# All four pieces of the first wqkv asked for behind the first x tile, the fourth in a place of its own

## The chip, the cores and the metric

The kernel runs on one Trainium2 chip, on all 8 of its cores. Two cores share one sequence of the batch; no core sends anything to another. The time is the device time of the slowest core, in microseconds (us), as the median of several runs. A core has five engines that each work through a queue of their own in order: TensorE (PE, with its weight loads PEld), VectorE (DVE), ScalarE (ACT), GpSimd (POOL) and SyncE (SP), which here only issues transfers (DMAs). They wait for one another through semaphores.

## The reference

```python
x = L0_attn_x                                                      # 4 x 1024 x 256
x = x + 0.5 * ffn(_layernorm(x), wqkv, ..., w1, b1, w2, b2)        # called ffn1 below
x = x + attn(_layernorm(x), Wq, Wk, Wv, Wo, q_norm_w, k_norm_w)    # causal attention, 16 heads
x = x + 0.5 * ffn(_layernorm(x), wqkv, ..., w1, b1, w2, b2)        # ffn2, the same weights

def _layer(x, wqkv, qs, ksc, wo, lg, lb, w1, b1, w2, b2):          # each ffn is two of these
    h = shift_token(x)
    q, k, v = jnp.split(h @ wqkv, 3, axis=-1)                      # 256 -> 3 x 512, 8 heads of 64
    q, k = rotary_xpos(l2norm(q) * qs, l2norm(k) * ksc)
    x = x + local_attention(q, k, v) @ wo                          # window of 128
    h = layernorm(shift_token(x)) * lg + lb
    a, g = jnp.split(h @ w1 + b1, 2, axis=-1)                      # 256 -> 2 x 682
    return x + (a * gelu(g)) @ w2 + b2
```

## The kernel before

A core works on up to 8 tiles of 128 tokens. The program has three parts: ffn1 (two layers, 16 tile steps), the causal attention, and ffn2 (two layers, 11 tile steps). The function `local_block` writes ffn1 and ffn2. For each part `whole_plan` gives every stage of every tile a time from a table (`SCHEDULES`), sorts them, and each engine's queue is written in that order. Nothing is reordered on the chip.

Every float32 product is made of three products of float32r halves, so each weight is split once it has landed. The weights of a layer come in 13 pieces (`PIECES`): four of wqkv (384 KB each), two of wo, four of w1, three of w2. A piece passes three stations. SP asks for it (stage WD, `load_piece`) into one of three places of the buffer `staged`, place n % 3. ACT copies it into the high half (stage WS, L949). DVE subtracts to get the low half (WS, L1091) and counts `piece_split`. Piece n may be asked for once piece n - 3 is split, so piece 3, the fourth of wqkv, waits for piece 0. The projection of the first tile (A1, `qkv`, L721 to L723 on PE) waits until all four pieces of wqkv are split.

In ffn1 the x tiles must also be brought in and normalised. SP issues x tile 0, three DMAs of masks (`prelude.load`, L199 to L201), and x tiles 1 to 7 (L625) before the first weights. Stage X takes the statistics on DVE (L1081, L1083) and the root on POOL; stage XN (L1086, DVE) normalises the tile. Stage H transposes a tile on PE (L847), ACT rounds it (L935), DVE takes the rest (L1052). POOL scales the rotary table `rot` (stage RS, L1239) and sets two buffers once (stage SET: a memset of qB, L1230, and a cast into kB, L1231). After A1, the squares (ACT), their sums (DVE) and the roots and products (stage AN, POOL, L1262 to L1273) lead to the transposes of q and k (A2, L729).

The buffer `room` (four rows of 512, 8 KB a partition) holds the two rotary products `by_cos` and `by_sin`. DVE first writes it in stage A1.

The eight small DMAs of `load_tables` (the norm's gains and the biases, element by element) are asked for behind the fourth piece of wqkv. They are first needed in stage E2, far later.

At the start of ffn2 the same code runs while the attention's last tiles are worked on. Its stages of ACT and DVE lie in the queues ahead of the attention's last M stage: ACT L1906, L1935 and L1942 and DVE L2093, which put the row maxima into qT. The scores on PE (L1700) wait for these.

## Time and profile before

| | us |
|---|---|
| median of 3 runs | 1106.1 (1105.71 to 1107.55) |
| the profiled execution | 1114.63 |
| span of its slowest core, core 2 | 1112.8 |
| spans of its 8 cores | 1095.2 to 1112.8 |
| PE busy on core 2 | 888.2 (80%) |
| DVE / ACT / POOL busy on core 2 | 654.8 / 545.3 / 444.4 |

Times in the rows count from the start of the core's span. A row of the timeline gives the start, the time taken, the engine, the line, the operation with what it writes and reads, the count of instructions merged into it, and in brackets the idle time of the engine before it with what ended that. SPq rows are issues of DMAs, not their landing.

### The profile page before, as it was taken

The page shows a single profiled execution, that of the slowest core. Times are in us where ns is not written, and L with a number is a line of the kernel's source. Part 1 is how long each engine was busy: PE and PEld are TensorE (multiplying, and loading weights), DVE is VectorE, ACT ScalarE, POOL GpSimd, SP SyncE. Part 2 cuts the span into 40 slices and gives each one's busy share as a digit, 9 for nine tenths or more (in the row PEclk, how much of TensorE's full clock was granted, in tenths as well). Part 3 has the DMA queues.
Part 4 walks back from the last instruction along what each step waited for, and adds up shares of the span by engine and source line. Part 5 has one row for each costly group of instructions (what it writes and reads, how often), then busy time and mean ns, then how long its engine had stood idle before and what let it go on. Part 6 is the DMA issues. An engine that isn't in the chain of part 4 may idle for free. (4 is left out here: it accounts for less than half of the span.)

```text
span 1112.8 us, 16787 instructions; the slowest of 8 cores (1095.2 to 1112.8 us)
## 1 busy us (share of the span) xinstructions
PE 888.2 (80%) x5841; PEld 745.3 (67%) x5841; DVE 654.8 (59%) x1832; ACT 545.3 (49%) x986; POOL 444.4 (40%) x585
## 2 busy tenths in 40 slices
PE   1479987988988888667888897995588886788996
PEld 1368886978777888656555554554467785667996
DVE  4777746566767653677888774124776425666342
ACT  2454654556565654324365756652464533454442
POOL 4766643645546522534212000026743124754121
PEclk9768877899999999968689998996798977777787
DMA  7220001000020012001000014000111200100000
GB/s 157 64 54 8 8 8 54 8 8 8 12 63 14 3 39 61 5 1 48 1 1 1 2 33 86 1 1 1 30 47 39 52 11 12 48 20 4 5 11 20
DMA packets 46980, 29.18 MB, mean 26 GB/s; under 512 B 29854, under 2 KB 42288, under 8 KB 46896
## 3 DMA queue, kind: packets, MB, share of 16 engines
q1 hardware_dynamic: 46896, 28.10, 9.9%
q8 instruction: 48, 0.79, 0.3%
q14 instruction: 36, 0.29, 0.1%
HBM read 25.73 MB, written 0.66 MB: 24 GB/s over the span
## 5 line engine op out<-in xcount | busy, mean ns | idle before, releaser
L1295 POOL TENSOR_TENSOR ffn_actT_lo<-ffn_act,ffn_actT_hi 128x256 fp32r<-128x256 f32 (+1 forms) x84 | 57.8, 694 | 148.9 <-ACT ffn_actT_hi L1038 148.3
L721 PE MATMUL ffn_work_ps<-ffn_hnT_hi,ffn_w_hi 128*128 128x256 f32 (+1 forms) x336 | 101.3, 302 | 12.6 <-DVE ffn_kA L1052 5.3
L989 ACT ACTIVATE ffn_probs<-ffn_st_ps 128x512 f32<-128x512 f32 (+1 forms) x108 | 59.6, 558 | 101.6 <-PE ffn_st_ps L775 100.8
L2062 DVE CUSTOM_DVE_ANT_0 attn_s_ps<-attn_s_ps,attn_rough_mask 128x512 f32<-128x512 f32 (+3 forms) x160 | 91.3, 629 | 17.4 <-PE attn_s_ps L1717 17.3
L723 PE MATMUL ffn_work_ps<-ffn_hnT_hi,ffn_w_lo 128*128 128x256 f32 (+1 forms) x336 | 98.9, 295 | 0.0
L722 PE MATMUL ffn_work_ps<-ffn_hnT_lo,ffn_w_hi 128*128 128x256 f32 (+1 forms) x336 | 98.7, 294 | 0.0
L721 PE MATMUL ffn_work_ps<-ffn_wqkv_hi,ffn_hT_hi 128*128 128x512 f32 x160 | 77.5, 485 | 22.0 <-DVE ffn_hT_lo L1052 15.0
L1264 POOL TENSOR_TENSOR ffn_inv<-ffn_inv,minus_half 128x8 f32<-128x8 f32 x53 | 89.7, 1692 | 4.4
L1700 PE MATMUL attn_st_ps<-attn_qT,attn_kT 128*128 128x256 f32 x288 | 77.8, 354 | 12.7 <-ACT attn_qT L1942 7.3
L1190 DVE SCALAR_TENSOR_TENSOR ffn_act<-ffn_work_ps,ffn_b,ffn_act 128x256 f32<-128x256 f32 (+1 forms) x84 | 38.7, 463 | 76.7 <-PE ffn_work_ps L723 49.3
L789 PE MATMUL ffn_o_ps<-ffn_v,ffn_probs 128*128 128x65 f32 x416 | 83.3, 292 | 0.0
L774 PE MATMUL ffn_st_ps<-ffn_qA,ffn_kA 128*128 128x256 f32 (+1 forms) x216 | 83.2, 386 | 0.0
L750 PE MATMUL ffn_s_ps<-ffn_kA,ffn_qA 128*128 128x256 f32 (+1 forms) x208 | 51.0, 330 | 39.6 <-DVE ffn_top L1142 35.7
L1700 PEld LDWEIGHTS attn_st_ps<-attn_qT,attn_kT 128*128 128x128 f32 x288 | 53.7, 207 | 36.9 <-ACT attn_probs L1897 17.0
L1142 DVE CUSTOM_DVE_ANT_0 ffn_s_ps<-ffn_s_ps,band 128x256 f32<-128x256 f32 (+1 forms) x176 | 69.0, 433 | 15.4 <-PE ffn_s_ps L750 15.2
L1283 POOL CAST ffn_kB<-ffn_kA 64x512 fp32r<-64x512 f32 x54 | 32.8, 607 | 108.9 <-ACT ffn_kA L935 108.9
L721 PEld LDWEIGHTS ffn_work_ps<-ffn_hnT_hi,ffn_w_hi 128*128 128x128 f32 x336 | 65.1, 194 | 16.2 <-DVE ffn_kA L1052 6.2
L787 PE MATMUL ffn_o_ps<-ffn_v,ffn_probs 128*128 128x65 f32 x368 | 75.2, 289 | 0.0
L1897 ACT ACTIVATE attn_probs<-attn_st_ps 128x512 f32<-128x512 f32 x96 | 55.2, 596 | 35.9 <-PE attn_st_ps L1709 23.0
L722 PE MATMUL ffn_work_ps<-ffn_wqkv_lo,ffn_hT_hi 128*128 128x512 f32 x160 | 71.8, 449 | 0.0
L723 PE MATMUL ffn_work_ps<-ffn_wqkv_hi,ffn_hT_lo 128*128 128x512 f32 x160 | 70.7, 442 | 0.0
L772 PE MATMUL ffn_st_ps<-band_bf,ident_bf 128*128 128x256 bf16 (+1 forms) x192 | 57.7, 300 | 14.8 <-ACT ffn_qB L997 8.7
(210 smaller groups left out, 2731.0 us busy)
## 6 DMA issues: line engine op xcount, KB each, us to landing
ffn_staged<-in_L_ffn_wqkv SPq DMA_DIRECT2D x16, 384.0 KB, 5.7
ffn_staged<-in_L_ffn_w SPq DMA_DIRECT2D x16, 341.0 KB, 3.7
ffn_rot<-in_rope_local SPq DMA_DIRECT2D x27, 128.0 KB, 4.1
ffn_staged<-in_L_ffn_wo SPq DMA_DIRECT2D x8, 256.0 KB, 4.8
ffn_x_shift<-x_tile SPq DMA_DIRECT2D x26, 63.5 KB
ffn_staged<-in_L_ffn_w SPq DMA_DIRECT2D x4, 384.0 KB, 3.5
x_tile<-in_L_attn_x SPq DMA_DIRECT2D x8, 128.0 KB, 4.0
ffn_staged<-in_L_ffn_w SPq DMA_DIRECT2D x4, 256.0 KB, 4.7
```

The lines of the kernel that those rows point to most:

```text
L721: eng.matmul(out, ahi, bhi, start=(k == 0), stop=False)
L722: eng.matmul(out, ahi, blo, start=False, stop=False)
L723: last = eng.matmul(out, alo, bhi, start=False, stop=(k == len(parts) - 1))
L774: eng.matmul(out3, kA[:, h, a, :], queries(qA, h), start=False, stop=False)
L787: eng.matmul(out[:, m, :], probs[:, (j - 1) % 2, h, P:2 * P], v1[:, of_v(j - 1), h, :], start=True, stop=False)
L789: last = eng.matmul(out[:, m, :], probs[:, j % 2, h, 0:P], v1[:, of_v(j), h, :], start=starts(j), stop=True)
L989: eng.activation(probs[:, n % 2, h:h2 + 1:h2 - h, mine], st.of(use)[:, :, mine], ACT.Exp).then_inc(st.freed(use), 1)
L1142: last = eng.tensor_tensor_reduce(rough, rough, band[:, keys], 1.0, MASKED, ALU.add, ALU.max, top[:, n % 2, h:h + 1])
L1264: chain.step(eng.tensor_tensor(inv[:, n % 2, mine], inv[:, n % 2, mine], c["minus_half"][:, mine], ALU.pow))
L1295: eng.tensor_tensor(actT_lo[0:rows, m, 0:width], act[0:rows, m % 2, 0:width], actT_hi[0:rows, m, 0:width].bitcast(F32), ALU.subtract)\
L1700: last = eng.matmul(bank[:, m * PT:(m + 1) * PT], kT[:, h // 2, j * P:(j + 1) * P], qT[:, h // 2, h % 2, n % 2, :], start=True, stop=not m ...
L2062: last = eng.tensor_tensor_reduce(keys, keys, mask, 1.0, MASKED, ALU.add, ALU.max, to)
```

## The change

It concerns both calls of `local_block`. Piece 3 (`ALONE`) gets a place of its own, inside `room`, and waits for nothing. The other pieces take turns in the three places of `staged`, so pieces 4, 5 and 6 now wait for pieces 0, 1 and 2, one piece earlier than before; from piece 7 on it is n - 3 as before. SP issues x tile 0, the masks, all four pieces of wqkv, the scales and the rotary table of tile 0, and then x tiles 1 to 7. The tables follow the rotary table of tile 1. In ffn1, stage XN of tile 1 is moved later by half a turn.

```diff
+    ALONE = 3
+    def slot_turn(n):
+        return n - (n > ALONE)
+    def piece_before(n):
+        turn = slot_turn(n) - SLOTS
+        return None if n == ALONE or turn < 0 else turn + (turn >= ALONE)
...
-            room_of = staged[:, piece % SLOTS, :]
+            room_of = (room[:, :, :, :].rearrange("p a g n -> p (a g n)")[:, 0:SLOT] if piece == ALONE
+                       else staged[:, slot_turn(piece) % SLOTS, :])
...
-                for n in of_layer_0 if x_0 is not None else []:
-                    load_x(n)
-                    if n == 0 and prelude:
+                waiting = of_layer_0 if x_0 is not None else []
+                if waiting:
+                    load_x(waiting[0])
+                    if prelude:
                         prelude.load(sp)
...
-                    if at == SLOTS:
-
+                    if at == ALONE + 1:
                         load_scales()
                     if stage == "WD":
-                        if n >= SLOTS:
-
-                            sp.wait_ge(piece_split, splits + n - SLOTS + 1)
+                        held = piece_before(n)
+                        if held is not None:
+                            sp.wait_ge(piece_split, splits + held + 1)
                         load_piece(n)
-                        if n == 2 * KD - 1:
-                            load_tables()
...
+                        if n == 0:
+                            for m in waiting[1:]:
+                                load_x(m)
+                        if n == 1:
+                            load_tables()
...
         "moved": [
-],
+            (0.500, "XN", 1)],
```

SP at the start of ffn1, before. The names are the destination and the DRAM input; `x7` counts equal rows in a run, and `ffn_b` is the biases.

```order
L625 DMA x_tile<-in_L_attn_x 128x256
L199 DMA band_edge<-in_edge_mask 128x256
L200 DMA ffn_act<-in_edge_mask 128x256
L201 DMA edge_keep<-in_edge_keep 128x1
L625 DMA x_tile<-in_L_attn_x 128x256 x7
L641 DMA ffn_staged<-in_L_ffn_wqkv 128x768 x3
L641 DMA ffn_qk_scale<-in_L_ffn_q_scale 128x2x64
L641 DMA ffn_qk_scale<-in_L_ffn_k_scale 128x2x64
L641 DMA ffn_rot<-in_rope_local 128x4x64
L641 DMA ffn_staged<-in_L_ffn_wqkv 128x768
L641 DMA ffn_lng<-in_L_ffn_ln_g 128x4x1
L641 DMA ffn_lnb<-in_L_ffn_ln_b 128x4x1
```

The same place now (the lines count 18 to 20 higher in the changed file):

```order
L642 DMA x_tile<-in_L_attn_x 128x256
L199 DMA band_edge<-in_edge_mask 128x256
L200 DMA ffn_act<-in_edge_mask 128x256
L201 DMA edge_keep<-in_edge_keep 128x1
L659 DMA ffn_staged<-in_L_ffn_wqkv 128x768 x3
L659 DMA ffn_room<-in_L_ffn_wqkv 128x768
L659 DMA ffn_qk_scale<-in_L_ffn_q_scale 128x2x64
L659 DMA ffn_qk_scale<-in_L_ffn_k_scale 128x2x64
L659 DMA ffn_rot<-in_rope_local 128x4x64
L642 DMA x_tile<-in_L_attn_x 128x256 x7
L659 DMA ffn_staged<-in_L_ffn_wo 128x2x256 x2
L659 DMA ffn_staged<-in_L_ffn_w 128x682 x3
```

The seven later x tiles have moved behind seven other DMAs, and the fourth piece stands in a row with the first three.

DVE at the start of ffn1, before. L1081 and L1083 are the statistics of tiles 0 and 1, L1086 their normalising, L1052 the low half of tile 0.

```order
L1081 BN_STATS ffn_x_bn<-x_tile 128x6
L1083 BN_AGGR ffn_x_mv<-ffn_x_bn 128x2
L1086 TENSOR_SCALAR x_tile<-x_tile,ffn_x_mv,ffn_x_rstd 128x256
L1081 BN_STATS ffn_x_bn<-x_tile 128x6
L1083 BN_AGGR ffn_x_mv<-ffn_x_bn 128x2
L1091 TENSOR_TENSOR ffn_wqkv_lo<-ffn_staged,ffn_wqkv_hi 128x768 x4
L1086 TENSOR_SCALAR x_tile<-x_tile,ffn_x_mv,ffn_x_rstd 128x256
L1052 TENSOR_TENSOR ffn_hT_lo<-ffn_work_ps,ffn_hT_hi 128x256
L1091 TENSOR_TENSOR ffn_wo_lo<-ffn_staged,ffn_wo_hi 128x512 x2
```

And now:

```order
L1101 BN_STATS ffn_x_bn<-x_tile 128x6
L1103 BN_AGGR ffn_x_mv<-ffn_x_bn 128x2
L1106 TENSOR_SCALAR x_tile<-x_tile,ffn_x_mv,ffn_x_rstd 128x256
L1101 BN_STATS ffn_x_bn<-x_tile 128x6
L1103 BN_AGGR ffn_x_mv<-ffn_x_bn 128x2
L1111 TENSOR_TENSOR ffn_wqkv_lo<-ffn_staged,ffn_wqkv_hi 128x768 x3
L1111 TENSOR_TENSOR ffn_wqkv_lo<-ffn_room,ffn_wqkv_hi 128x768
L1072 TENSOR_TENSOR ffn_hT_lo<-ffn_work_ps,ffn_hT_hi 128x256
L1106 TENSOR_SCALAR x_tile<-x_tile,ffn_x_mv,ffn_x_rstd 128x256
L1111 TENSOR_TENSOR ffn_wo_lo<-ffn_staged,ffn_wo_hi 128x512 x2
```

The normalising of tile 1 has moved behind the low half of tile 0. The statistics of tile 1 still stand ahead of all four splits.

SP at the start of ffn2, before:

```order
L641 DMA ffn_staged<-in_L_ffn_wqkv 128x768 x3
L641 DMA ffn_qk_scale<-in_L_ffn_q_scale 128x2x64
L641 DMA ffn_qk_scale<-in_L_ffn_k_scale 128x2x64
L641 DMA ffn_staged<-in_L_ffn_wqkv 128x768
L641 DMA ffn_lng<-in_L_ffn_ln_g 128x4x1
```

And now:

```order
L659 DMA ffn_staged<-in_L_ffn_wqkv 128x768 x3
L659 DMA ffn_room<-in_L_ffn_wqkv 128x768
L659 DMA ffn_qk_scale<-in_L_ffn_q_scale 128x2x64
L659 DMA ffn_qk_scale<-in_L_ffn_k_scale 128x2x64
L659 DMA ffn_staged<-in_L_ffn_wo 128x2x256 x2
```

Here too the fourth piece has moved up into a row with the first three, ahead of the first wait for a split.

## Rows read from the trace of the kernel before

**Rows 1.** The view of the cores: span and mean granted clock.

```profile
core 2: 1112.8 us, clock 0.860
core 4: 1095.2 us, clock 0.897
```

**Rows 2.** Timeline of SP's issues on core 2, start of ffn1.

```profile
2.59 3.29 SPq L625 DMA_DIRECT2D x_tile<-in_L_attn_x  x7
5.92 1.39 SPq L641 DMA_DIRECT2D ffn_staged<-in_L_ffn_wqkv  x3
...
14.13 0.34 SPq L641 DMA_DIRECT2D ffn_staged<-in_L_ffn_wqkv  x1
...
15.54 4.11 SPq L641 DMA_DIRECT2D ffn_b<-in_L_ffn_b  x6
```

**Rows 3.** Timeline of the other engines, core 2, start of ffn1.

```profile
5.42 0.40 POOL L223 CAST band_edge_T<-ffn_act 128x256 bf16<-128x256 f32 x1 [1.90 <-DMA edge_keep<-in_edge_keep]
...
7.16 0.42 DVE L1081 BATCH_NORM_STATS2 ffn_x_bn<-x_tile 128x6 f32<-128x256 f32 x1
...
7.62 0.18 DVE L1083 BATCH_NORM_AGGREGATE ffn_x_mv<-ffn_x_bn 128x2 f32<-128x6 f32 x1
...
12.27 0.84 ACT L949 ACTIVATE ffn_wqkv_hi<-ffn_staged 128x768 fp32r<-128x768 f32 x1 [10.26 <-DMA ffn_staged<-in_L_ffn_wqkv]
...
15.53 1.10 POOL L1239 TENSOR_TENSOR ffn_rot<-ffn_rot,ffn_qk_scale 128x128 f32<-128x128 f32 x1 [6.76 <-DMA ffn_rot<-in_rope_local]
...
18.15 0.84 ACT L949 ACTIVATE ffn_wqkv_hi<-ffn_staged 128x768 fp32r<-128x768 f32 x1 [2.82 <-DMA ffn_staged<-in_L_ffn_wqkv]
...
19.75 2.84 POOL L1231 CAST ffn_kB<-ident 128x3072 fp32r<-128x3072 f32 x1
19.90 2.83 DVE L1086 TENSOR_SCALAR x_tile<-x_tile,ffn_x_mv,ffn_x_rstd 128x256 f32<-128x256 f32 x1
...
23.21 0.77 PE L721 MATMUL ffn_work_ps<-ffn_wqkv_hi,ffn_hT_hi 128*128 128x512 f32 x1 [15.01 <-DVE ffn_hT_lo L1052]
...
38.09 0.77 ACT L949 ACTIVATE ffn_w_hi<-ffn_staged 128x682 fp32r<-128x682 f32 x1 [6.03 <-DMA ffn_staged<-in_L_ffn_w]
...
39.44 1.94 PE L729 MATMUL ffn_work_ps<-ident,ffn_qk_tok 128*128 128x128 f32 x8 [9.98 <-POOL ffn_qk_tok L1273]
```

**Rows 4.** The view of line L625, core 2: issue to landing of the eight x tiles.

```profile
DMA to landing us min/median/max: 2.1/4.0/4.9
```

**Rows 5.** Timeline of core 7, the same stretch.

```profile
18.77 0.86 DVE L1086 TENSOR_SCALAR x_tile<-x_tile,ffn_x_mv,ffn_x_rstd 128x256 f32<-128x256 f32 x1
...
20.11 0.77 PE L721 MATMUL ffn_work_ps<-ffn_wqkv_hi,ffn_hT_hi 128*128 128x512 f32 x1 [11.30 <-DVE ffn_hT_lo L1052]
...
37.23 1.94 PE L729 MATMUL ffn_work_ps<-ident,ffn_qk_tok 128*128 128x128 f32 x8 [9.95 <-POOL ffn_qk_tok L1273]
```

**Rows 6.** Timeline of core 2, start of ffn2's weights inside the attention.

```profile
663.11 1.29 SPq L641 DMA_DIRECT2D ffn_staged<-in_L_ffn_wqkv  x3
...
675.92 2.30 ACT L949 ACTIVATE ffn_wqkv_hi<-ffn_staged 128x768 fp32r<-128x768 f32 x3
...
677.78 0.34 SPq L641 DMA_DIRECT2D ffn_staged<-in_L_ffn_wqkv  x1
...
681.32 0.84 ACT L949 ACTIVATE ffn_wqkv_hi<-ffn_staged 128x768 fp32r<-128x768 f32 x1 [3.10 <-DMA ffn_staged<-in_L_ffn_wqkv]
...
682.19 0.96 DVE L1091 TENSOR_TENSOR ffn_wqkv_lo<-ffn_staged,ffn_wqkv_hi 128x768 fp32r<-128x768 f32 x1 [2.71 <-ACT ffn_wqkv_hi L949]
...
684.10 1.22 PE L1700 MATMUL attn_st_ps<-attn_qT,attn_kT 128*128 128x256 f32 x4 [6.54 <-ACT attn_qT L1942]
```

**Rows 7.** Stretches, core 2: length, busy PE, PEld, DVE, ACT, POOL (count), clock, DMA share, GB/s.

```profile
682.00:684.00 2.00, 0.00 (x0) 0.00 (x0) 1.78 (x2) 1.90 (x5) 0.00 (x0) 0.50 0.58 4
684.00:692.00 8.00, 7.35 (x36) 4.78 (x36) 1.08 (x2) 4.74 (x9) 0.00 (x0) 0.50 0.88 193
701.50:709.50 8.00, 7.18 (x58) 4.41 (x61) 1.41 (x6) 6.62 (x12) 1.94 (x5) 1.00 0.01 2
```

More of the change, by code:

```diff
@@ L368, in whole_plan @@
         for n in range(len(pieces)):
-            at = next(k for k, x in enumerate(timed) if x[1] == ("WS", n - SLOTS)) + 1 if n >= SLOTS else n
+            held = piece_before(n)
+            at = n if held is None else next(k for k, x in enumerate(timed) if x[1] == ("WS", held)) + 1
             timed.insert(at, (timed[max(at - 1, 0)][0], ("WD", n)))
@@ L478, in base @@
             return counts.get(semaphore.num, 0)
-        piece_in = [sem(f"piece_in{n}") for n in range(SLOTS)]
+        piece_in = [sem(f"piece_in{n}") for n in range(SLOTS + 1)]
         piece_hi, piece_split = sem("piece_hi"), sem("piece_split")
@@ L548, in piece_count, with of_slot @@
             def piece_count(n):
-                return base(piece_in[n % SLOTS]) + sum(32 if pieces[m][1:3] == ("2", HF) else 16
-                                                       for m in range(n % SLOTS, n + 1, SLOTS))
+                mine = [m for m in range(n + 1) if of_slot(m) == of_slot(n)]
+                return base(piece_in[of_slot(n)]) + sum(32 if pieces[m][1:3] == ("2", HF) else 16 for m in mine)
+            def of_slot(n):
+                return SLOTS if n == ALONE else slot_turn(n) % SLOTS
             def shifts(n):
@@ L680, in sync @@
                 for at, (stage, n, *_) in enumerate(plan):
[L681 removed]
+                    if at == ALONE + 1:
                         load_scales()
                     if stage == "WD":
[L685 to L687 removed]
+                        held = piece_before(n)
+                        if held is not None:
+                            sp.wait_ge(piece_split, splits + held + 1)
                         load_piece(n)
[L689 to L690 removed]
                     if stage == "RT":
@@ L1308, in run @@
                 signals.leave(x.semaphore, x.end)
-            for n in range(SLOTS):
-                signals.leave(piece_in[n], piece_count(max(m for m in range(len(pieces)) if m % SLOTS == n)))
+            for n in range(SLOTS + 1):
+                signals.leave(piece_in[n], piece_count(max(m for m in range(len(pieces)) if of_slot(m) == n)))
             signals.leave(piece_hi, base(piece_hi) + len(pieces))
```

4 lines of the change are left out of this document (2 added, 2 removed).

## The prediction

> **What bounds the kernel now.** I read the cores first, then the timeline of the first 40 us, then the waits, and last the one other place where the changed code runs, the start of ffn2's weights. All eight cores do the same work, yet core 4 needs 1095.2 us at a mean granted clock of 0.897 and core 2 1112.8 us at 0.860 [rows 1]. So a part of the time is PE's clock, and a change of a few us has to be found in a place, not in the sum.
>
> At the start PE does three transposes and then waits 15.01 us for the first projection, which starts at 23.21 us [rows 3]. Before it, in a row: SP issues seven x tiles until 5.9 us, and only then three pieces of wqkv; the fourth is issued at 14.13 us, when the first has been split [rows 2]. ACT gets the first piece at 12.27 and the fourth at 18.15, after an idle of 2.82 us [rows 3]. DVE splits it, normalises x tile 1 (2.83 us), makes the low half of tile 0, and PE starts. Nothing else is worked on meanwhile that could hide this: these 23 us are wholly on the path.
>
> In ffn2 the same four pieces come while the attention is at work. Three have long landed when ACT copies them at 675.92. The fourth is issued at 677.78, ACT idles 3.10 us for it, DVE 2.71 us, and since the attention's row maxima are queued behind it, PE idles 6.54 us until 684.10 [rows 6]. In that gap the clock falls to 0.50, and it stays there until about 692 [rows 7].
>
> **Part 1: the first x tile to the first matmul.** The fourth piece no longer waits, but the DVE queue decides. The statistics of x tile 1 stand ahead of all four splits, and x tile 1 is now asked for behind the pieces, the scales and the rotary table. So DVE waits for it; call its landing T. Behind this wait are the four splits and the low half, and PE behind them.
>
> T is worked out from amounts. Before, the last x tile is issued at 2.59 + 3.29 x 6/7 = 5.4 and lands 4.9 us later, at 10.3 [rows 2, 4]. From there to 15.5, when POOL gets the rotary table [rows 3], land three pieces of 384 KB, the scales (128 KB) and the rotary table (128 KB): 1408 KB in 5.2 us, 271 KB per us. Now the masks land at 5.4 as before (POOL's cast at 5.42 waits for them [rows 3]), and behind them come four pieces, scales, rotary table and x tile 1: 1920 KB, 7.1 us. T = 12.5. The four high halves of ACT, 0.84 us each, are done by then but for the end of the last.
>
> From T: statistics, 7.16 to 7.80 before, 0.64; four splits of 0.96, 3.84 [rows 3, 6]; from the end of L1086 at 22.73 to the matmul at 23.21, 0.48 [rows 3]. Together 5.0, so the first matmul starts at 17.5 instead of 23.2: 5.7 us earlier on core 2. The bounds: at the rate of the seven x tiles (896 KB from 5.4 to 10.3, 183 KB per us) T would be 15.9 and the matmul at 20.9, a gain of 2.3. If x tile 1 did not queue behind the pieces, it could land 2.1 us after its issue at about 6.7 [rows 4], and then the fourth piece decides: 5.4 + 1536 / 271 = 11.1, one high half, one split and 0.9 for the rest give 13.8, a gain of 9.4. I take 17.5, because the rate is that of the same pieces in the same queue.
>
> XN of tile 1 leaves the path. On core 2 it took 2.83 us, as it began just behind POOL's cast of 2.84 us; on core 7, where it came earlier, 0.86 [rows 3, 5]. Now it stands behind the low half at 17.5. POOL works off the statistics of tile 1, the rotary table, the memset and the cast from T on as well, so it may stall again, but then only the splits of wo and the statistics of tile 2 stand behind it, and tile 0's sums are due 5 us after the first matmul. I cost it at nothing; without that cover it is up to 2.4.
>
> L1239 took 1.10 us on POOL beside DVE's splits [rows 3]. The Trainium skill (SBUF — State Buffer, "Who interferes with whom") says that a DVE instruction with two SBUF inputs contends with a GpSimd instruction that reads SBUF, and that the second to issue waits for the first. By it a split could be the one that waits, 1.1 us on the path and a sum of 6.9 instead of 8.0; the row has POOL as the one that was long.
>
> Not all of the 5.7 reaches the next stage. From the first matmul to the transposes of q and k it is 16.2 us on core 2 (39.44) and 17.1 on core 7, which started 3.1 us earlier but got there only 2.2 earlier [rows 3, 5]. With 17.1, core 2 gets there at 34.6, 4.8 us earlier; core 7 would, from the same 17.5, gain 2.6. The slowest core counts, and it need not be one that had the stall: I take 4.2, from 1.4 (T = 15.9) to 8.
>
> **Part 2: the tables.** Their eight issues (4.11 us for the six of the biases alone [rows 2]) leave the place ahead of wo and now stand ahead of the last piece of w1. Before, that piece reaches ACT at 38.09, 1.35 us before PE's transposes at 39.44 [rows 3], and the ACT work on these is queued behind it. SP gets to the tables once the second piece of wo is split, and needs some 5 us for them; the split that releases the last piece of w1 comes at about the same time. So the cost lies between 0 and 4.1; I take 0.3. Pieces 4, 5 and 6 are asked for a piece earlier and behind no tables, which covers the same stretch. Moving the x tiles costs nothing else: each later one is needed a turn later, and all seven are issued by 10 us.
>
> **Part 3: ffn2.** The fourth piece is issued right behind the three at 663.11, 12 us before ACT takes the first. ACT's idle of 3.10 goes. DVE's idle of 2.71 goes too; its next work, half of the row maxima, follows the fourth split. PE therefore starts 2.7 to 3.1 earlier; I take 2.9. What is late next is ACT's own chain of four copies and the maxima, which stays.
>
> PE's gap shrinks from 6.5 to 3.6 us. In the 8 us behind the gap at 0.50 it did 36 matmuls; the same pattern at full clock from 701.5 on did 58 [rows 7]. At full clock those 8 us would have been 8 x 36/58 = 5.0, so 3.0 is the most that the clock can give; 0 is the least. The clock had fallen by 682, 4.4 us into the gap [rows 7]. With 3.6 us of it I expect a fall in many cores, but a shorter one: 1.2. The Trainium skill (TensorE: Matmul & The Clock Gate, "What's actually happening") says that half rate is the default and that only activity releases it; by that PE would have to earn the clock again after any such gap, and the sum is 6.8 instead of 8.0.
>
> **The sum.** 4.2 + 2.9 + 1.2 - 0.3 = 8.0. On core 2 of the profiled execution it is 8.6 (4.8 in the first term), 1114.6 to 1106.0. That execution is 0.8% above the median of the runs; the gains are waits, which don't scale, so I take 8.0 off the median: 1098.1.
>
> **The rivals.**
> Clock not given back (0.20): PE stays at 0.50 as long as before. For it: the gap stays above 3 us. Then 8.0 - 1.2 = 6.8 is gained, 1099.3.
> A split waits for POOL (0.05): of the two that overlap in the new order, DVE's split and POOL's rotary table, the split is the one held, for the 1.10 us of L1239 [rows 3], on the path. Then 6.9 is gained, 1099.2.
> x tile 1 late (0.10): T at 15.9 or so. For it: small rows (1 KB) moved at 183 KB per us before. Then 1.4 + 2.9 + 1.2 - 0.3 = 5.2 and 1100.9.
> x tile 1 early (0.06): it overtakes the pieces, first term 8. Then 11.8 and 1094.3. Against it: before, the pieces came behind the x tiles, not among them.
> Nothing arrives at the end (0.05): the stages between 40 us and 660 us have a bound of their own, or the last w1 piece takes back 4.1, and the clock gives nothing. Then 2 or less is left: 1105. Against it: tile 0 has only waits in front of it.
> Slower (0.04): PE, with 9 us less idle, is granted less clock in the long stretches. Between cores 4 and 2, 17.6 us go with 0.037 of clock [rows 1], 4.8 us per 0.01. From a loss of 0.017 the gain is gone; at 0.025 the kernel is at 1110. For it: the cores differ that much already. Against it: the gaps removed are under 1% of the span.
>
> **How the numbers follow.** The forecast (0.50) is 1098.1. The range must hold 0.8: from the early case, partly, to beyond the late one, 1093.5 to 1102.5. Measurement tells 0.2% (2.2 us) from no change. Faster by more than that: 0.50 + 0.20 + 0.05 + 0.10 + 0.06 = 0.91; within: 0.05; slower: 0.04.
>
> **What would show it.** In the new profile: the first SP issue of wqkv at 2.6; the fourth high half of ACT with its end near 12; a DVE idle of some 4 to 5 us ahead of the second L1101, ended by x tile 1 at 12 to 13; the first L741 of PE (the projection) at 17 to 18; the transposes of q and k at 34 to 35; ACT's four copies in ffn2 in one row without idle, PE's gap there 3.4 to 3.9, and less time at 0.50 behind it. The prediction is wrong if x tile 1 lands before the pieces, if the last w1 piece reaches ACT later than the transposes, or if the clock of the long stretches moves by over 0.01.

## The result, and the profile after

| | before | after |
|---|---|---|
| median, runs of one session, us | 1107.18 (6 runs, 1105.71 to 1108.21) | 1102.85 (6 runs, from 1100.93) |
| ratio, 95% interval | | 0.9961 (0.9949 to 0.9972) |
| profiled execution, us | 1114.63 | 1100.93 |
| spans of the 8 cores | 1095.2 to 1112.8 | 1088.4 to 1099.2 |

The ratio is a gain of 4.3 us (3.1 to 5.6), where 8.0 were forecast. Taken on the 1106.1 of the forecast it is 1101.8. One of the six runs of after, at 1113.57, was a disturbed one and is not in the ratio. The two profiled executions differ by 13.7 us, but most of that is the clock of the one before ([rows 1]), so nothing is read from that difference. The slowest core is now core 5, and the eight spans lie within 10.8 us of each other (17.6 before):

The view of the cores, after:

```profile
core 5: 1099.2 us, clock 0.890
...
core 7: 1088.4 us, clock 0.903
```

**The start of ffn1.** SP's issues on core 5, after. They answer to [rows 2]; columns as there.

```profile
2.58 1.37 SPq L659 DMA_DIRECT2D ffn_staged<-in_L_ffn_wqkv  x3
...
4.00 0.43 SPq L659 DMA_DIRECT2D ffn_room<-in_L_ffn_wqkv  x1
...
6.55 6.13 SPq L642 DMA_DIRECT2D x_tile<-in_L_attn_x  x7
```

The pieces are asked for from 2.6 us on, as forecast. The seven x tiles take 6.13 us to issue, where they took 3.29 when nothing stood ahead of them [rows 2]. The other engines of core 5, answering to [rows 3]:

```profile
12.15 0.84 ACT L969 ACTIVATE ffn_wqkv_hi<-ffn_room 128x768 fp32r<-128x768 f32 x1 [0.81 <-DMA ffn_room<-in_L_ffn_wqkv]
...
15.75 0.43 DVE L1101 BATCH_NORM_STATS2 ffn_x_bn<-x_tile 128x6 f32<-128x256 f32 x1 [8.37 <-DMA x_tile<-in_L_attn_x]
...
16.31 2.66 DVE L1111 TENSOR_TENSOR ffn_wqkv_lo<-ffn_staged,ffn_wqkv_hi 128x768 fp32r<-128x768 f32 x3
...
17.40 1.14 POOL L1244 TENSOR_TENSOR ffn_x_rstd<-ffn_x_rstd,minus_half 128x1 f32<-128x1 f32 x1
...
18.89 1.21 DVE L1111 TENSOR_TENSOR ffn_wqkv_lo<-ffn_room,ffn_wqkv_hi 128x768 fp32r<-128x768 f32 x1
...
20.36 2.94 DVE L1106 TENSOR_SCALAR x_tile<-x_tile,ffn_x_mv,ffn_x_rstd 128x256 f32<-128x256 f32 x1
20.50 2.65 POOL L1250 MEMSET ffn_qB<- 128x3072 f32 x1
...
20.58 0.76 PE L741 MATMUL ffn_work_ps<-ffn_wqkv_hi,ffn_hT_hi 128*128 128x512 f32 x1 [12.25 <-DVE ffn_hT_lo L1072]
...
23.11 2.79 POOL L1251 CAST ffn_kB<-ident 128x3072 fp32r<-128x3072 f32 x1
23.22 3.83 DVE L1111 TENSOR_TENSOR ffn_wo_lo<-ffn_staged,ffn_wo_hi 128x512 fp32r<-128x512 f32 x2
...
27.52 0.67 DVE L1130 TENSOR_REDUCE ffn_ss<-ffn_squares 128x8 f32<-128x512 f32 x1
...
38.02 0.77 ACT L969 ACTIVATE ffn_w_hi<-ffn_staged 128x682 fp32r<-128x682 f32 x1 [5.88 <-DMA ffn_staged<-in_L_ffn_w]
...
38.80 1.51 PE L749 MATMUL ffn_work_ps<-ident,ffn_qk_tok 128*128 128x128 f32 x6 [12.11 <-POOL ffn_qk_tok L1293]
```

The fourth high half ends at 12.99, as forecast. Then DVE waits for x tile 1 until 15.75, and that is the first fault: 12.5 was forecast, and on the eight cores it is 14.51 to 15.75. Behind the landing the sum of the forecast holds: from 15.75 to the projection it is 4.83 us, where 5.0 were taken. The projection starts at 20.58 (19.33 to 20.58 on the cores), where core 2 had 23.21 and core 7 20.11 before [rows 3, 5]. The second fault stands behind it. The normalising of tile 1 takes 2.94 us beside POOL's memset, the two low halves of wo 3.83 us beside POOL's cast. So the sums of tile 0 start at 27.52, though their squares were ready (ACT L992 ends at 25.6), and the transposes of q and k come 18.2 us behind the projection on every core, instead of 16.2 to 17.4 before (the forecast took 17.1). They start at 37.55 to 38.80, against 37.23 to 39.47 before.

What was moved in the same time tells why x tile 1 is late. Stretches of core 5, after; the columns are those of [rows 7], the last two DMA share and GB/s:

```profile
0.00:15.70 15.70, 0.90 (x3) 0.50 (x3) 1.82 (x7) 4.92 (x6) 3.71 (x16) 1.00 0.75 188
...
5.50:12.00 6.50, 0.90 (x3) 0.50 (x3) 0.41 (x1) 2.53 (x3) 1.19 (x3) 1.00 0.83 224
12.00:15.70 3.70, 0.00 (x0) 0.00 (x0) 0.00 (x0) 1.11 (x2) 0.00 (x0) 1.00 0.87 252
```

And the stretches of core 2, before. The last is the one from which the forecast took its rate:

```profile
0.00:15.50 15.50, 0.90 (x3) 0.50 (x3) 4.39 (x12) 3.81 (x4) 4.54 (x18) 1.00 0.72 178
...
5.40:10.30 4.90, 0.90 (x3) 0.50 (x3) 0.93 (x3) 0.00 (x0) 2.00 (x5) 1.00 0.91 223
10.30:15.50 5.20, 0.00 (x0) 0.00 (x0) 2.06 (x3) 2.53 (x3) 0.00 (x0) 1.00 0.72 199
```

From 10.3 to 15.5 the queue moved 5.2 x 199 = 1.03 MB, not the 1408 KB (1.44 MB) whose landings fall into that time. The rest had moved earlier, among the x tiles. So 271 KB per us was never a rate of the queue, which moved 199 to 252 in these stretches.

The whole stretch before is a test of this bookkeeping: 15.5 x 178 = 2.76 MB were moved, and all that was asked for ahead of the fourth piece is 2688 KB, 2.75 MB. After, until x tile 1 is there, 15.7 x 188 = 2.95 MB were moved. Up to and with x tile 1 only 2304 KB (2.36 MB) were asked for: x tile 0, the masks, four pieces, the scales, the rotary table and x tile 1. So 0.59 MB more were moved, and nothing but x tiles 2 to 7 had been asked for behind it: they moved before x tile 1 was complete. On the other seven cores it is 0.4 to 0.6 MB. The Trainium skill (DMA: Bandwidth & Descriptors, "Queues, rings and completion order") says that a transfer is split over up to 16 engines with a ring each and that completion is not first in, first out. The 0.59 MB agree with that; which engine was late no row here shows.

**The start of ffn2.** Timeline of core 5, after, answering to [rows 6]:

```profile
663.55 1.29 SPq L659 DMA_DIRECT2D ffn_staged<-in_L_ffn_wqkv  x3
...
664.88 0.43 SPq L659 DMA_DIRECT2D ffn_room<-in_L_ffn_wqkv  x1
...
676.36 2.30 ACT L969 ACTIVATE ffn_wqkv_hi<-ffn_staged 128x768 fp32r<-128x768 f32 x3
...
678.56 0.83 ACT L969 ACTIVATE ffn_wqkv_hi<-ffn_room 128x768 fp32r<-128x768 f32 x1
...
681.32 0.74 PE L1720 MATMUL attn_st_ps<-attn_qT,attn_kT 128*128 128x256 f32 x4 [3.33 <-ACT attn_qT L1962]
```

ACT's four copies stand in a row and PE's gap is 3.33 us on every core, where it was 6.07 to 6.78 (mean 6.35): 3.0 less. The first four matmuls take 0.74 us instead of 1.22, so the clock had not yet fallen. It falls about 1 us later, to 0.50, the lower of its two levels (1.2 GHz of 2.4). The second us and the 16 us behind the gap, core 5 after, then the 16 us of core 2 before:

```profile
682.32:683.32 1.00, 0.72 (x3) 0.65 (x3) 0.42 (x1) 0.81 (x2) 0.00 (x0) 0.54 1.11 304
...
681.32:689.32 8.00, 7.26 (x36) 4.38 (x36) 1.41 (x2) 4.92 (x8) 0.00 (x0) 0.57 0.72 118
689.32:697.32 8.00, 8.00 (x74) 5.22 (x70) 0.50 (x2) 4.34 (x8) 0.00 (x0) 1.00 0.07 17
```

```profile
684.10:692.10 8.00, 7.45 (x36) 4.78 (x36) 0.98 (x2) 4.79 (x8) 0.00 (x0) 0.50 0.87 193
692.10:700.10 8.00, 8.00 (x77) 5.10 (x70) 0.50 (x2) 4.48 (x9) 0.00 (x0) 0.99 0.00 1
```

The clock of the first 8 us is 0.57 instead of 0.50, and yet PE does the same 36 matmuls in them: at its start, where the clock is still full, it waits for ACT's probabilities. In the next 8 us it does not do more either (74 against 77).

### The profile page after: what moved, and what is told of

Read it like the earlier page. It is cut to its first block and busy times, and to the rows that moved or that the text cites. A ratio compares the mean times of both kernels' runs of the same rounds, so it can differ in the third digit from the quotient of the medians.

```text
span 1099.2 us, 16787 instructions; the slowest of 8 cores (1088.4 to 1099.2 us)
## 1 busy us (share of the span) xinstructions
PE 868.9 (79%) x5841; PEld 724.5 (66%) x5841; DVE 656.8 (60%) x1832; ACT 544.7 (50%) x986; POOL 445.4 (41%) x585
## 5 line engine op out<-in xcount | busy, mean ns | idle before, releaser
L741 PE MATMUL ffn_work_ps<-ffn_hnT_hi,ffn_w_hi 128*128 128x256 f32 (+1 forms) x336 | 99.3, 296 | 11.6 <-DVE ffn_kA L1072 5.6
L742 PE MATMUL ffn_work_ps<-ffn_hnT_lo,ffn_w_hi 128*128 128x256 f32 (+1 forms) x336 | 96.4, 287 | 0.0
L741 PE MATMUL ffn_work_ps<-ffn_wqkv_hi,ffn_hT_hi 128*128 128x512 f32 x160 | 78.5, 491 | 20.8 <-DVE ffn_hT_lo L1072 12.2
L770 PE MATMUL ffn_s_ps<-ffn_kA,ffn_qA 128*128 128x256 f32 (+1 forms) x208 | 49.3, 320 | 43.4 <-DVE ffn_top L1162 39.5
L1210 DVE SCALAR_TENSOR_TENSOR ffn_act<-ffn_work_ps,ffn_b,ffn_act 128x256 f32<-128x256 f32 (+1 forms) x84 | 38.6, 463 | 73.0 <-PE ffn_work_ps L743 37.2
L809 PE MATMUL ffn_o_ps<-ffn_v,ffn_probs 128*128 128x65 f32 x416 | 80.2, 283 | 0.0
L794 PE MATMUL ffn_st_ps<-ffn_qA,ffn_kA 128*128 128x256 f32 (+1 forms) x216 | 79.7, 371 | 0.0
L1303 POOL CAST ffn_kB<-ffn_kA 64x512 fp32r<-64x512 f32 x54 | 32.7, 605 | 104.4 <-ACT ffn_kA L955 104.3
L741 PEld LDWEIGHTS ffn_work_ps<-ffn_hnT_hi,ffn_w_hi 128*128 128x128 f32 x336 | 62.4, 186 | 15.7 <-DVE ffn_kA L1072 6.6
L807 PE MATMUL ffn_o_ps<-ffn_v,ffn_probs 128*128 128x65 f32 x368 | 72.6, 280 | 0.0
L749 PE MATMUL ffn_work_ps<-ident,ffn_qk_tok 128*128 128x128 f32 x216 | 37.9, 334 | 41.7 <-POOL ffn_qk_tok L1293 37.9
```

Of the source, the lines that this page charges most:

```text
L741: eng.matmul(out, ahi, bhi, start=(k == 0), stop=False)
L742: eng.matmul(out, ahi, blo, start=False, stop=False)
L794: eng.matmul(out3, kA[:, h, a, :], queries(qA, h), start=False, stop=False)
L807: eng.matmul(out[:, m, :], probs[:, (j - 1) % 2, h, P:2 * P], v1[:, of_v(j - 1), h, :], start=True, stop=False)
L809: last = eng.matmul(out[:, m, :], probs[:, j % 2, h, 0:P], v1[:, of_v(j), h, :], start=starts(j), stop=True)
```

## The experiments

Each kernel is the changed kernel with the edit shown, unless another is named. The first projection and the transposes of q and k are the first starts of PE L741 and L749, smallest to largest of the eight cores in one execution. "Saved" is (1 - ratio) x 1107 us.

| run | projection | transposes | mean of the transposes | ratio, 95% | saved, us |
|---|---|---|---|---|---|
| before | 20.1 to 23.2 | 37.2 to 39.5 | 38.5 | 1 | |
| after | 19.3 to 20.6 | 37.6 to 38.8 | 38.2 | 0.9961 (0.9949 to 0.9972) | 4.3 |
| head_only | 19.4 to 21.0 | 37.6 to 39.2 | 38.5 | 0.9995 (0.9986 to 1.0004) | 0.6 |
| ffn2_only | 20.1 to 23.6 | 37.2 to 40.6 | 39.5 | 0.9976 (0.9966 to 0.9986) | 2.7 |
| x1_fifth | 16.7 to 18.2 | 34.8 to 36.4 | 35.5 | 0.9934 (0.9921 to 0.9946) | 7.3 |
| set_early | 18.7 to 20.7 | 35.2 to 37.1 | 36.3 | 0.9948 (0.9936 to 0.9961) | 5.8 |
| no_move | 19.7 to 21.0 | 36.3 to 38.3 | 37.3 | 0.9945 (0.9927 to 0.9963) | 6.1 |
| tables_back | 19.3 to 20.7 | 37.5 to 38.9 | 38.3 | 0.9969 (0.9957 to 0.9982) | 3.4 |
| swap_set | 19.7 to 20.8 | 36.2 to 37.7 | 37.0 | 0.9945 (0.9926 to 0.9965) | 6.1 |
| x1_fifth_set | 16.8 to 18.3 | 33.1 to 35.4 | 33.9 | 0.9924 (0.9899 to 0.9948) | 8.4 |
| x1_fifth_no_move | 17.2 to 19.6 | 34.5 to 36.2 | 35.5 | 0.9926 (0.9914 to 0.9938) | 8.2 |
| stats_behind_set | 16.0 to 16.6 | 32.2 to 33.7 | 33.0 | 0.9908 (0.9886 to 0.9930) | 10.2 |
| stats_behind_swap | 16.0 to 17.4 | 32.3 to 33.9 | 33.4 | 0.9905 (0.9889 to 0.9921) | 10.5 |
| fifth_behind_swap | 16.3 to 17.0 | 32.7 to 34.1 | 33.6 | 0.9914 (0.9897 to 0.9931) | 9.5 |

The table also shows how much these starts vary from one execution to the next. Before and ffn2_only have the same start, and their means of the transposes are 1.0 us apart; the changed kernel, head_only and tables_back, which differ little there, lie within 0.3.

### Which place brings the gain: head_only and ffn2_only

```diff
-    ALONE = 3
+    ALONE = 3 if x_0 is not None else 10 ** 6    # head_only; ffn2_only: if x_0 is None
```

The call that has no piece in a place of its own issues x tiles, scales and tables as before, and ffn2_only has no moved XN.

> The change at the start of ffn1 alone; ffn2 asks for its weights as before. Theory A (the gain of the whole change, 4.3 us, comes from ffn2, and the start gives little): the transposes of q and k of tile 0 start at 37.5 to 38.8 us on the cores as with the whole change, against 37.2 to 39.5 before, and the time is 0 to 1.5 us below before, a ratio of 0.9986 to 1.0. Rival B (the start brings the 4.2 us of the forecast after all, and what is saved in ffn2 is lost again behind it): 4 us below before, 0.996. In either case PE's gap ahead of the attention's scores in ffn2's start is 6 to 7 us, as before.

> The change in ffn2 alone: its fourth piece of wqkv gets its own place, ffn1 starts as before. Theory A: PE's gap is 3.3 us instead of 6.1 to 6.8 on all cores, the first four scores behind it take 0.74 instead of 1.22 us, and the time falls by 2.9 + 1.2 = 4.1 us, a ratio of 0.9963; the start (first projection at 20.1 to 23.2 us) is that of before. Rival B: what is saved in the gap is lost behind it: 0 to 1 us, 0.999 to 1.0. Rival C (the gap's 2.9 us arrive, the clock gives nothing): 0.9974.

For head_only theory A was right: the start alone brings 0.6 us (-0.4 to 1.5). ffn2 alone brings 2.7 (1.5 to 3.8): the gap and the scores came as theory A had them, the 4.1 us did not. Together the two give 3.3, inside the interval of the whole change (3.1 to 5.6). The scores behind the gap, head_only on core 4:

```profile
680.62 1.22 PE L1725 MATMUL attn_st_ps<-attn_qT,attn_kT 128*128 128x256 f32 x4 [6.41 <-ACT attn_qT L1967]
```

and ffn2_only on core 2:

```profile
684.41 0.73 PE L1725 MATMUL attn_st_ps<-attn_qT,attn_kT 128*128 128x256 f32 x4 [3.33 <-ACT attn_qT L1967]
```

On the size of the clock's part, the runs speak for C rather than A. C's 2.9 us, the gap alone, lies inside the interval, and 4.1 lies outside. The two traces agree: from the first of these scores to the end of its span a core needs 418.3 to 418.7, 414.5 to 415.1 or 411.5 us with the long gap (head_only, eight cores: span minus start of that row) and 417.8 to 418.1, 414.6 to 414.8 or 411.3 us with the short one (ffn2_only). The cores fall into three groups of the same sizes in both (four, three and one core), and between groups the short gap is 0.2 to 0.5 us better in the mean. So the clock gives back about 0.3 us, an estimate from one execution of each.

### The wait for x tile 1: x1_fifth

x tile 1 is asked for right behind the four pieces, so it is the fifth of these transfers.

```diff
                     if at == ALONE + 1:
+                        if waiting:
+                            load_x(waiting[1])
                         load_scales()
...
-                            for m in waiting[1:]:
+                            for m in waiting[2:]:
```

> The changed kernel with x tile 1 asked for right behind the four pieces of wqkv, ahead of the scales and the rotary table. Theory A (x tile 1 was late since the scales and the rotary table, 256 KB that took from about 12 to 15 us, came in one queue ahead of it): its statistics start on DVE at 12.4 to 12.9 us instead of 15.1 to 15.8, the first projection at 17.2 to 17.9 instead of 19.3 to 20.6. The transposes of q and k then come 16.2 to 18.2 us later, at 33.5 to 36.1 instead of 37.5 to 38.8, and the time is 2 to 4 us below the changed kernel, 0.9925 to 0.995 of before. Rival B (every transfer behind 1.5 MB of weights comes that late, whatever stands ahead of it): statistics not before 14.5, less than 0.7 us gained. Rival C (DVE's splits are not what holds the start back, but POOL's chain of the rotary table, the memset and the cast, which still begins with the table's landing at 14 to 15): the projection comes earlier and the transposes less than 1 us earlier.

Core 2:

```profile
13.37 0.43 DVE L1103 BATCH_NORM_STATS2 ffn_x_bn<-x_tile 128x6 f32<-128x256 f32 x1 [5.81 <-DMA x_tile<-in_L_attn_x]
...
18.20 0.77 PE L743 MATMUL ffn_work_ps<-ffn_wqkv_hi,ffn_hT_hi 128*128 128x512 f32 x1 [9.69 <-DVE ffn_hT_lo L1074]
...
36.41 1.94 PE L751 MATMUL ffn_work_ps<-ident,ffn_qk_tok 128*128 128x128 f32 x8 [10.64 <-POOL ffn_qk_tok L1295]
```

Theory A holds. One DMA moved ahead of three others brings x tile 1 at 12.2 to 13.4 us, the projection and the transposes 2.7 us earlier in the mean, and 3.0 us of time (7.3 - 4.3). The lag from projection to transposes stays at 18.0 to 18.2, so this run repairs the first fault only. What is saved at the transposes arrives at the end.

The amount alone does not explain the 2.7 us. The three DMAs are 256 KB (0.26 MB), 1.1 us at the 234 KB per us that core 5 moved from 5.5 to 15.7 in the changed kernel. But here x tiles 2 to 7 are asked for three DMAs behind x tile 1 and not right behind it, and when it is complete only 0.1 to 0.4 MB of what stands behind it have been moved, in place of 0.4 to 0.6.

### POOL's hold on DVE: set_early, no_move, swap_set

set_early puts the memset and the cast behind the root of x tile 0:

```diff
-            ("TAIL", -1.566), ("SET", 0.778)],
+            ("TAIL", -1.566), ("SET", -0.500)],
```

> The changed kernel with POOL's memset of qB and cast into kB (stage SET) put behind the root of x tile 0, where POOL has nothing to do until x tile 1 lands. Theory A (behind the first projection, the memset and the cast hold DVE's normalising of tile 1, 2.94 us instead of 0.86, and its two low halves of wo, 3.83 us instead of 1.4, and so delay the sums of tile 0): the first projection stays at 19.3 to 20.6 us, both DVE steps take their short times, and the transposes of q and k come 16.0 to 16.5 us behind the projection instead of 18.2, at 35.5 to 36.9. The time is 1.5 to 2.2 us below the changed kernel, 0.994 to 0.9948 of before. Rival B (the lag of 18.2 comes from the weights' arrival at ACT and not from POOL): both DVE steps are short, the lag stays above 17.5, and nothing is gained.

Core 0:

```profile
20.08 0.40 DVE L1106 TENSOR_SCALAR x_tile<-x_tile,ffn_x_mv,ffn_x_rstd 128x256 f32<-128x256 f32 x1
...
20.69 0.69 DVE L1111 TENSOR_TENSOR ffn_wo_lo<-ffn_staged,ffn_wo_hi 128x512 fp32r<-128x512 f32 x1 [0.21 <-ACT ffn_wo_hi L969]
...
23.41 0.69 DVE L1111 TENSOR_TENSOR ffn_wo_lo<-ffn_staged,ffn_wo_hi 128x512 fp32r<-128x512 f32 x1 [2.02 <-ACT ffn_wo_hi L969]
...
36.39 1.94 PE L749 MATMUL ffn_work_ps<-ident,ffn_qk_tok 128*128 128x128 f32 x8 [9.96 <-POOL ffn_qk_tok L1293]
```

The same DVE steps take 0.40 and 0.69 us, the lag is 16.0 to 17.1 us (up to 0.6 above what was expected), and the time is 1.5 us below the change's, though the two intervals overlap. At the transposes theory A is clear: 1.9 us earlier in the mean. That is the second fault, and it is POOL's memset and cast.

no_move takes away the moved step:

```diff
         "moved": [
-            (0.500, "XN", 1)],
+],
```

> The changed kernel with the normalising of x tile 1 back in its old place, ahead of the low half of tile 0. Theory A (behind the low half it runs into POOL's memset, 2.94 us, and pushes the low halves of wo into POOL's cast; in its old place it would start at about 20.0 us on the slowest core, half a us ahead of the memset, and take 0.4 to 0.9): the first projection comes 0.4 to 0.9 us later, both low halves of wo take 0.69 us each, the transposes of q and k come 16.2 to 17.3 us behind the projection, and 0 to 1.5 us earlier than in the changed kernel; time 0.9947 to 0.9961 of before. So the moved step would have brought nothing. Rival B (the step was rightly moved off the path): the projection and the transposes are both 0.4 to 0.9 us later, 0.9965 to 0.997 of before. Rival C (it waits for the memset in its old place too): both 2.4 us later, 0.998.

Core 0:

```profile
20.00 0.41 DVE L1106 TENSOR_SCALAR x_tile<-x_tile,ffn_x_mv,ffn_x_rstd 128x256 f32<-128x256 f32 x1
...
20.52 2.66 POOL L1250 MEMSET ffn_qB<- 128x3072 f32 x1
...
20.66 0.67 DVE L1111 TENSOR_TENSOR ffn_wo_lo<-ffn_staged,ffn_wo_hi 128x512 fp32r<-128x512 f32 x1
...
23.06 0.69 DVE L1111 TENSOR_TENSOR ffn_wo_lo<-ffn_staged,ffn_wo_hi 128x512 fp32r<-128x512 f32 x1 [1.73 <-ACT ffn_wo_hi L969]
23.13 3.24 POOL L1251 CAST ffn_kB<-ident 128x3072 fp32r<-128x3072 f32 x1
```

In its old place the normalising takes 0.41, ends ahead of the memset, and both low halves get past the cast on six of eight cores (on the other two the second one is held, 3.00 and 3.23 us, and the transposes come at 38.2). The transposes are 0.9 us earlier in the mean; rivals B and C had them later. The time is 1.8 us lower than the change's, but the two intervals overlap. So the moved step shortened the path to the projection by 0.5 us in the mean (19.96 against 20.42), and took about 0.9 us at the transposes.

The memset's hold on the normalising could have been read before the change. On core 7 its 0.86 us [rows 5] was itself a wait. It ends at 19.63, 0.14 us behind this row:

```profile
16.84 2.65 POOL L1230 MEMSET ffn_qB<- 128x3072 f32 x1
```

On cores 3 and 6 it took 1.09 and 0.65 us and ended 0.15 us behind the memset as well. In the changed kernel, too, it ends 0.15 us behind the memset (23.30 and 23.15 on core 5).

swap_set puts the cast ahead of the memset:

```diff
+                        eng.tensor_copy(kB...).then_inc(set_once, 1)
                         eng.memset(qB...).then_inc(set_once, 1)
-                        eng.tensor_copy(kB...).then_inc(set_once, 1)
```

(The arguments behind qB and kB are left out here.)

> The changed kernel with POOL's cast into kB ahead of its memset of qB (in both calls), all else as it is. Theory A (the cast, which reads SBUF, holds every DVE step with its operands in SBUF; the memset, which reads nothing, holds the normalising but not the subtractions): the normalising of tile 1 is held by the cast, 2.9 to 3.1 us as before the swap, but the low halves of wo behind it run beside the memset in 0.69 us each. The sums of tile 0 then begin when the squares are there, the transposes of q and k come 16.2 to 17.2 us behind the projection instead of 18.2, at 35.6 to 37.8, and the time is 1 to 2 us below the changed kernel, 0.9943 to 0.9952 of before. Rival B (the memset holds the subtractions just as well): nothing changes. Rival C (it is POOL's own end, at 5.4 us behind the rotary table, that starts the chain of tile 0, whatever DVE does): the low halves are short, the lag stays at 18.2.

Core 0:

```profile
20.17 0.40 DVE L1106 TENSOR_SCALAR x_tile<-x_tile,ffn_x_mv,ffn_x_rstd 128x256 f32<-128x256 f32 x1
20.32 2.85 POOL L1250 CAST ffn_kB<-ident 128x3072 fp32r<-128x3072 f32 x1
...
20.52 3.79 DVE L1111 TENSOR_TENSOR ffn_wo_lo<-ffn_staged,ffn_wo_hi 128x512 fp32r<-128x512 f32 x2
...
23.11 2.67 POOL L1253 MEMSET ffn_qB<- 128x3072 f32 x1
```

The transposes moved as theory A said, 1.2 us earlier in the mean (lag 16.5 to 17.1), but not in its way. The normalising got in ahead of the cast and took 0.40 us, not 2.9, on all eight cores. The first low half was held until the cast ended, and the second ran beside the memset. It ends at 24.3, 1.5 us before the memset does, so the memset does not hold this step. The time, 6.1 us saved, has an interval that overlaps the change's.

### The tables: tables_back

```diff
                             for m in waiting[1:]:
                                 load_x(m)
-                        if n == 1:
                             load_tables()
```

> The changed kernel with the eight issues of the tables ahead of the weights of wo again, right behind the x tiles. Theory A (their place costs nothing either way: SP idles from the last x tile at 12.7 us until the first split at 17, and the transposes of tile 0 wait for POOL, not for the last piece of w1): wo is asked for at most 0.7 us later, the transposes stay at 37.5 to 38.8, the time stays within 0.1% of the changed kernel, 0.9951 to 0.9971 of before. Rival B (the new place of the tables costs the 0.3 us of the sum or more, since they stand ahead of the last piece of w1): that piece reaches ACT 1 to 4 us earlier than in the changed kernel and the time falls by more than 0.3 us. Rival C (they now delay wo, and with it DVE's sums): the transposes 1 us later or more.

Theory A: transposes at 37.5 to 38.9, and a ratio whose interval overlaps the change's widely. Their place costs nothing that these runs can tell. The last piece of w1 reaches ACT 16.3 to 17.2 us behind the projection instead of 16.5 to 18.1 (on core 5 above 38.02 - 20.58 = 17.4), 0.9 us earlier in the mean, but the transposes don't wait for it: they wait for POOL in both. The margin is thin, though. In the changed kernel that piece starts on ACT 0.1 to 1.7 us ahead of the transposes. In x1_fifth on core 7 it starts 0.55 us behind them, and ACT's first copy of the transposed q comes 0.2 us late.

### Both faults repaired: x1_fifth_set and x1_fifth_no_move

x1_fifth with the SET of set_early, and x1_fifth without the moved XN.

> x tile 1 asked for ahead of the scales and the rotary table, and POOL's memset and cast behind the root of x tile 0, both together. Theory A (two separate costs, the wait for x tile 1 and POOL's hold on DVE): they add up. First projection at 16.7 to 18.2 us, transposes of q and k 16.0 to 16.5 later, at 32.8 to 34.6; time 0.9961 x 0.9973 x 0.9987, or 3.0 us and 2.1 us below the changed kernel, 0.9905 to 0.992 of before. Rival B (one cost hides the other; with the early projection the sums of tile 0 wait for the rotary table or for the weights of w1 instead): the transposes not before 35 us and no more than 1 us below the time with x tile 1 alone, 0.9925 to 0.9934.

> The changed kernel with x tile 1 asked for ahead of the scales and the rotary table, and without the moved normalising; POOL as it is. Theory A (the two faults of the changed order, repaired in the simplest way): projection at 17.2 to 18.3 us, the normalising takes 0.4 to 0.9, the first low half of wo stands ahead of the cast, which starts at 19.7 to 21, and the second stands ahead of it in some cores. The transposes of q and k come at 33.6 to 35.7 and the time is 0.991 to 0.9935 of before. Rival B (the second low half runs into the cast in most cores, since that follows the rotary table and not the projection): transposes at 34.8 to 36.4, no gain over x tile 1 alone, 0.9934.

x1_fifth_set puts the projection at 16.8 to 18.3 and the transposes at 33.1 to 35.4, mean 33.9. The prediction had 17.5 and 34.6 for the changed kernel. This one saves 8.4 us (5.8 to 11.2), about the 8.0 that the prediction gave the change. At the transposes the two repairs add up (38.2 - 33.9 = 4.3; alone they gave 2.7 and 1.9). In the time that can't be told: 0.9924 lies just outside the 0.9905 to 0.992 of theory A, the 0.9934 of x1_fifth lies inside its interval.

In x1_fifth_no_move rival B was right: no gain over x1_fifth. The projection and the low halves came earlier than in no_move, but so did the cast, and it held one or both low halves on six of the eight cores. On the other two, cores 2 and 3, x tile 1 was there only at 14.3 and 14.5, against 12.0 to 12.9: the same order of transfers does not always bring it at the same time. Core 5:

```profile
20.21 3.85 DVE L1113 TENSOR_TENSOR ffn_wo_lo<-ffn_staged,ffn_wo_hi 128x512 fp32r<-128x512 f32 x2 [2.34 <-ACT ffn_wo_hi L971]
20.26 3.25 POOL L1253 CAST ffn_kB<-ident 128x3072 fp32r<-128x3072 f32 x1
```

### DVE's order in place of the DMA's: stats_behind_set, stats_behind_swap, fifth_behind_swap

```diff
-            (0.500, "XN", 1)],
+            (0.500, "XN", 1), (0.800, "X", 1)],
```

The line moves the statistics of x tile 1 (stage X) behind the splits and the low half of tile 0. All three runs also have the early SET of set_early; the second and the third have the cast first, and the third has x tile 1 asked for fifth.

> The order of transfers of the changed kernel, but on DVE the statistics of x tile 1 stand behind the four splits and the low half of tile 0, and POOL's memset and cast are early. Theory A (DVE's queue order, not the pieces, holds the first projection of the changed kernel): the projection no longer waits for x tile 1, which lands at 14.5 to 15.7. The fourth piece lands at about 12, its high half ends at 13.0, so the projection starts at 14.4 to 14.7 if the splits run beside the transfers, up to 15.8 if POOL's cast at 9.3 to 12.1 holds one of them. The transposes of q and k 16.0 to 17.5 later, at 30.4 to 33.3; time 0.988 to 0.9915 of before. Rival B (the pieces' splits, with their high halves, are as late as x tile 1 anyway, or the rotary table's landing at 14 to 15 and POOL's products behind it set the sums): the transposes not before 35, 0.993 to 0.9948.

The projection no longer waits for x tile 1: 16.0 to 16.6, with x tile 1 asked for where it is in the changed kernel. The transposes are at 32.2 to 33.7, and 10.2 us are saved. So it is the place of the statistics ahead of the splits that made x tile 1's landing matter. The projection is up to 0.8 us later than the bound I had given, as the cast held the splits: the first three take 5.22 us on core 0, where they take 2.66 without it.

> Statistics of x tile 1 behind the splits, memset and cast early, the cast first. Theory A (in the run with the memset first, the cast at 9.2 to 12.0 us held a split and cost 1.5 us): the cast now stands at 6.7 to 9.6 us, holds at most the first split until about 9.6, and the other three follow their pieces. The projection starts at 14.4 to 14.9 us instead of 16.0 to 16.6, the transposes of q and k at 31.0 to 32.2 instead of 32.2 to 33.7. Time 0.989 to 0.991 of before. Rival B (the memset holds the splits too): the projection stays at 16.0 or later.

> The same, and x tile 1 asked for ahead of the scales and the rotary table. Theory A (x tile 1 stands on no path once its statistics are behind the splits, so its place in the queue is worth nothing more): projection and transposes as in the run with the late x tile 1, within 0.5 us, and the same time within 0.15%. Rival B (the rotary table, now 0.35 us later, becomes the bound of tile 0's sums): transposes 0.3 to 1 us later. Rival C (the root of tile 1 now comes ahead of the rotary table's products on POOL, which frees the sums): transposes up to 1 us earlier.

The first of these expectations missed. Neither the projection nor the transposes (32.3 to 33.9, where 31.0 to 32.2 were expected) were earlier; that the ratio lies inside the expected range is no sign for its mechanism. Core 0 of stats_behind_swap:

```profile
6.58 2.74 POOL L1250 CAST ffn_kB<-ident 128x3072 fp32r<-128x3072 f32 x1
6.66 5.42 DVE L1106 TENSOR_SCALAR x_tile<-x_tile,ffn_x_mv,ffn_x_rstd 128x256 f32<-128x256 f32 x1 [2.55 <-POOL ffn_x_rstd L1244]
...
9.27 2.66 POOL L1253 MEMSET ffn_qB<- 128x3072 f32 x1
...
12.00 2.68 DVE L1111 TENSOR_TENSOR ffn_wqkv_lo<-ffn_staged,ffn_wqkv_hi 128x768 fp32r<-128x768 f32 x3
```

I had looked at the splits and left out what stands ahead of them: the normalising of tile 0 is held by the cast and by the memset behind it, 5.42 us, and the splits begin at 12.0. Rival B had the right time for the projection, but not the cause. The memset holds the normalising, and the splits queue behind that. The third run agrees with theory A: with the statistics behind the splits, x tile 1's place in the queue is worth nothing (transposes 33.4 and 33.6 in the mean; the times overlap).

These three are the fastest kernels found, 9.5 to 10.5 us below before. Their intervals overlap one another; none of them reaches the change's (0.9949 to 0.9972).

## Why the prediction missed

Forecast 1098.1, range 1093.5 to 1102.5; measured 1102.85, and 4.3 us in place of 8.0. The median lies 0.4 us above the range's end, and the sign was right.

**What bounds the kernel.** Right for both places, and that the start is wholly on the path was right too: what was taken from the transposes there came out at the end in about that size (x1_fifth 2.7 us and 3.0, stats_behind_set 5.2 and 5.9; in all runs above within 1.4 us).

**Part 1, the landing T.** Here the forecast failed: "Together 1408 KB in 5.2 us, 271 KB per us", and from it T = 12.5. The mechanism, DVE waiting for x tile 1 ahead of all splits, was the one found. The size was wrong by 2.0 to 3.3 us (14.51 to 15.75 less 12.5), in two ways that the stretches above show. Landings in a stretch are not the bytes moved in it: 1.44 MB landed, 1.03 MB moved. And what is asked for behind a transfer takes bandwidth before it is complete, 0.59 MB here. From 5.5 to 15.7 core 5 moved 2.39 MB in 10.2 us, 234 KB per us. Of the 2.36 MB up to x tile 1, 0.56 MB had moved by 5.5; the other 1.80 take 7.7 us at that rate and would have been there at 13.2. So of the 3.2 us that T was late on core 5, some 0.7 are the rate and 2.5 the tiles behind; both are estimates from these stretches. The prediction's argument that the pieces came behind the x tiles and not among them fails by the same bytes. The rival "x tile 1 late" (T at 15.9, first term 1.4, chance 0.10) was near to what happened, though its reason, a rate of 183 KB per us for small rows, was not: the queue moved 224 to 252.

**Part 1, the normalising at nothing.** The second failed step: "I cost it at nothing; without that cover it is up to 2.4". Its cover, 5 us until the sums, was counted for the normalising alone. But the two low halves of wo and the statistics of tile 2 use the same 5 us, and POOL holds two of the four steps in a row (2.94 and 3.83 instead of 0.40 and 1.38, from set_early). So the lag was 18.2, not 17.1, on every core. Without the hold it is 16.0 to 17.1. The prediction had read core 7's 0.86 us as the step's own time; the step takes 0.40, and the rest was the memset (no_move above). The forecast named the rule of the Trainium skill (SBUF — State Buffer, "Who interferes with whom") for the splits and POOL's rotary table. That rival did not come: the last split took 1.21 instead of 0.96 us, 0.25 more where 1.10 were named. The same section of the Trainium skill also says that tensor_scalar can enter a mode in which it takes both port pairs and contends with GpSimd, while an instruction with two SBUF inputs contends only with a GpSimd instruction that reads. I did not apply this to the normalising. The memset's hold on the normalising (2.94), the cast's on the low halves and the low half that ran beside the memset agree with it; what does not agree stands at the end.

Together: first term forecast 4.2, measured 0.6 (-0.4 to 1.5).

**Part 2, the tables.** Taken 0.3, measured nothing that can be told (tables_back).

**Part 3, ffn2.** The gap shrank by 3.0 (2.9 forecast), to 3.33 (a little under the 3.4 to 3.9 expected), and ffn2_only saved 2.7. The clock's 1.2 is the third step that missed, as a size: about 0.3. It was worked out from the matmuls that full clock would add over 8 us. But the clock that came back was that of the first us behind the gap, in which PE waits for ACT anyway. The rival "clock not given back" (0.20) was right about the size of this term. It was not right in its condition: the first us behind the gap is now at full clock. The Trainium skill's rule that half rate is the default (TensorE: Matmul & The Clock Gate, "What's actually happening") was given as 6.8 for the sum; the clock did fall behind a gap of 3.33 us on all eight cores.

**The sum again**, with what was measured: 0.6 + 3.0 + 0.3 - 0 = 3.9, against 4.3 (3.1 to 5.6).

**Chances.** x tile 1 late, the clock not given back and the normalising without its cover were each named, the first two as rivals that exclude one another. They came together, and all three point the same way. A range that held all three at once would have ended near 1104.5: 8.0 less 2.8 (late), less 1.2 (clock), less 2.4 (cover) is 1.6.
